# Two transformer layers on eight cores: another order in the head, and sums of squares from ScalarE's accumulator

## The chip, the cores and the metric

The kernel runs on the eight cores of one Trainium2 chip. Each core works on two of sixteen sequences and never talks to another. The metric is the device time in microseconds of the slowest core, and lower is better. A core has a matrix engine (TensorE, PE in the profile), a vector engine (VectorE, DVE), a scalar engine for activations and copies (ScalarE, ACT), a general engine (GpSimd, POOL), and a queue from which all loads are issued (SyncE, SP).

## The reference

x has 16 sequences of 256 tokens by 256 channels. Layer 0 is conditioned by a small network on `cond`, layer 1 by another one. Both have 16 heads of 16 channels.

```python
# layer 0
tp = swiglu(cond @ w_t1 + b_t1) @ w_t2 + b_t2
shift1, scale1, shift2, scale2 = split(tp, 4)
rms(x, g) = x * rsqrt(mean(x * x) + EPS) * g
h = rms(x, g1) * (1 + scale1) + shift1
q, k, v = split(h @ w_qkv + b_qkv, 3);  q, k = rope(q), rope(k)
x = x + (softmax(q k^T / 4) v) @ w_ao + b_ao
h = rms(x, g2) * (1 + scale2) + shift2
a, gate = split(h @ w_fc + b_fc, 2);  x = x + (a * silu(gate)) @ w_fo + b_fo
# layer 1
mod = silu(cond) @ ada_w.T + ada_b          # shift, scale, gate, twice
h = layernorm(x) * (1 + scale) + shift      # mean and variance
x = x + gate * (masked attention(h) @ proj_w.T + proj_b)
x = x + gate * (gelu(h' @ fc1_w.T + fc1_b) @ fc2_w.T + fc2_b)
```

## The kernel before

Every engine's instructions are written out by hand, in four tables of steps named `place.kind.number` (`ORDER`). The place has a stream letter, the layer and the sequence: `c` is the conditioning, `a` what comes before the attention (norm, q/k/v, rows, their transposes, scores for the row maxima), `b` the attention proper (exponentials, values, projection), `f` and `g` the feed-forward part, `w` the splitting of the feed-forward weights of layer 0 into two 16-bit parts. Each engine takes its table strictly from the top. Engines wait for one another by semaphores, inside the steps. SP's loads stand in a list of their own, in the `sync` block.

The head, up to the first score, goes like this. `c00.t1` is the first conditioning product (L836, 128 columns), `t1e` copies it, `t1t` transposes it, `t1b` adds the bias, `t1tanh` (ACT) and `t1act` (DVE, L603 to L605) make `act_wide`. `c00.t2` is the second product (L836, 256 columns; its weights lie in the buffers `rope_c` and `rope_s`). `t2e`, `t2t` and `mods0` turn it into scales and shifts. In parallel `a00.stats` (DVE, L650 to L664: two bn_stats, two bn_aggr, two products, one sum), `pow` (GpSimd, L411), `rstd` and `norm` (DVE, L682) normalise x0; `turn_x` (L893) transposes, `h` (L481, L719) scales. `a00.qkv.0` to `.3` (L902) give q and k of two token tiles and then v. `qk` (ACT, L485) and `v` (L492) evict. The rotary step is `cos` (DVE, L745), `sin` (GpSimd, L454, two instructions for each tile: even and odd) and their sum `qkr` (DVE, L750). `hi` (ACT, L507) writes the high 16-bit parts and `rows` (DVE, L766) the low ones. `turn.0` to `.3` (L961) transpose k and q, `keep.0` to `.3` (ACT L516, DVE L779) evict them, and `score` (L974) begins. `smax` (L783) are the row maxima that pace this part. `ada` is the 384-wide conditioning product of layer 1 on TensorE. `warm` is a dummy matmul on zeros (L848). `xb` (GpSimd, L443) adds the output bias to the residual and needs `b_row`. `whi` (ACT, L472) and `wlo` (GpSimd, L424) split a piece of the feed-forward weights that was loaded into `probs` (pieces 0 and 1) or `w_fc` (2 and 3). `bias` (GpSimd, L415 and L417) splits the qkv bias, for which the first qkv matmul waits.

Of the kernel before, what the change touches and what calls it, by code (L numbers as in the profile page):

```python
# [56 lines left out]
def scored(n):  # L57
# [11 lines left out]
        b00.st.1 c00.adat.0 a00.score.8 b00.st.2 a00.score.9 a00.turn.5 b00.st.3 a00.score.10 b00.st.4
        a00.score.11 b00.st.5 a00.score.12 b00.values.0 b00.st.6 a00.score.13 a00.turn.6 c00.warm.0 b00.st.7  # L70
        a00.score.14 a00.score.15 c00.warm.0 b00.st.8 b00.st.9 b00.values.1 a00.turn.7 c00.warm.0 b00.st.10
        b00.st.11 b00.st.12 b00.st.13 b00.values.2 b00.st.14 b00.st.15 a01.turn_x.0 c00.gates.0 b00.values.3
        a01.qkv.0 b00.heads.0 a01.qkv.1 b00.on_turn.0 b00.on_turn.1 c00.warm.0 c00.warm.0 b00.proj.0
# [4 lines left out]
        a01.score.9 a01.turn.5 f00.fc.7 b01.st.2 b01.st.3 a01.score.10 a01.score.11 a01.score.12 f00.fo.0
        a01.score.13 b01.st.4 b01.st.5 b01.values.0 a01.turn.6 a01.score.14 a01.score.15 b01.st.6 b01.st.7
        f00.fo.1 b01.st.8 b01.st.9 b01.values.1 b01.st.10 b01.st.11 a01.turn.7 f00.fo.2 f00.fo.3 b01.st.12  # L80
        b01.st.13 b01.values.2 b01.st.14 b01.st.15 b01.values.3 a10.turn_x.0 b01.heads.0 b01.on_turn.0
        b01.on_turn.1 b01.proj.0 b01.proj.1 a10.qkv.0 a10.qkv.1 a10.qkv.2 a10.qkv.3 a10.turn.0 a10.turn.1
        a10.turn.2 f01.turn_x.0 a10.turn.3 a10.score.0 a10.score.1 f01.fc.0 f01.fc.1 a10.score.2 a10.score.3
        a10.score.4 f01.fc.2 a10.score.5 f01.fc.3 a10.turn.4 f01.fc.4 a10.score.6 a10.score.7 b10.st.0
        b10.st.1 f01.fc.5 a10.score.8 a10.score.9 b10.st.2 b10.st.3 f01.fc.6 f01.fc.7 a10.turn.5
        a10.score.10 a10.score.11 f01.fo.0 a10.score.12 a10.score.13 f01.fo.1 a10.turn.6 a10.score.14
        a10.score.15 f01.fo.2 f01.fo.3 b10.st.4 b10.st.5 b10.values.0 b10.st.6 b10.st.7 a10.turn.7 b10.st.8
        b10.st.9 b10.values.1 a11.turn_x.0 b10.st.10 b10.st.11 a11.qkv.0 b10.st.12 b10.st.13 a11.qkv.1
        a11.qkv.2 a11.qkv.3 a11.turn.0 a11.turn.1 a11.turn.2 b10.values.2 a11.turn.3 a11.score.0 b10.st.14
        b10.st.15 a11.score.1 a11.score.2 a11.score.3 b10.values.3 a11.score.4 a11.score.5 b10.heads.0  # L90
        a11.turn.4 a11.score.6 a11.score.7 b10.on_turn.0 b10.on_turn.1 b10.proj.0 b10.proj.1 a11.score.8
        a11.score.9 a11.turn.5 b11.st.0 b11.st.1 a11.score.10 b11.st.2 b11.st.3 a11.score.11 b11.st.4
        b11.st.5 b11.values.0 b11.st.6 b11.st.7 a11.score.12 a11.score.13 a11.turn.6 f10.turn_x.0 b11.st.8
        b11.st.9 a11.score.14 b11.values.1 a11.score.15 b11.st.10 b11.st.11 f10.fc.0 a11.turn.7 f10.fc.1
        b11.st.12 b11.st.13 b11.values.2 b11.st.14 b11.st.15 f10.fc.2 b11.values.3 f10.fc.3 b11.heads.0
        b11.on_turn.0 b11.on_turn.1 b11.proj.0 b11.proj.1 f10.fo.0 f10.fo.1 f10.fo.2 f10.fo.3 g11.turn_x.0
        g11.fc.0 g11.fc.1 g11.fc.2 g11.fc.3 g11.fo.0 g11.fo.1 g11.fo.2 g11.fo.3
    """,
    "DVE": """
        c00.wide.0 c00.t1e.0 c00.t1b.0 c00.silu.0 a00.stats.0 c00.t1act.0 a00.rstd.0 c00.t2e.0 a00.norm.0  # L100
        a00.norm.1 c00.mods0.0 a00.h.1 c00.mods0.1 a00.cos.0 a00.cos.1 a00.qkr.0 a00.rows.0 a00.qkr.1
        a00.rows.1 a00.keep.1 a00.keep.3 c00.adae.0 a00.smax.0 a00.smax.1 a00.smax.2 a00.smax.3 a00.slots.0
        a00.smax.4 a00.smax.5 a00.smax.6 a00.smax.7 a00.slots.1 a00.smax.8 a00.smax.9 a00.smax.10
        a00.smax.11 a00.slots.2 a00.smax.12 a00.smax.13 a00.smax.14 a00.smax.15 a00.slots.3 a01.stats.0
        c00.mods1.0 a01.rstd.0 a01.norm.0 a01.norm.1 a01.h.1 a01.cos.0 b00.on.0 b00.on.1 c00.gates.0
        a01.cos.1 b00.res.0 b00.res.1 f00.stats.0 a01.qkr.0 a01.rows.0 a01.qkr.1 f00.rstd.0 f00.norm.0
        f00.norm.1 a01.rows.1 f00.h.1 f00.hlo.0 a01.keep.1 a01.keep.3 a01.smax.0 f00.silu.0 f00.hid.0
        a01.smax.1 a01.smax.2 f00.silu.1 f00.hid.1 a01.smax.3 f00.silu.2 f00.hid.2 a01.slots.0 a01.smax.4
        a01.smax.5 f00.silu.3 f00.hid.3 f00.silu.4 f00.hid.4 a01.smax.6 a01.smax.7 a01.slots.1 f00.silu.5
        f00.hid.5 a01.smax.8 a01.smax.9 f00.silu.6 f00.hid.6 a01.smax.10 a01.smax.11 a01.slots.2 a01.smax.12  # L110
        a01.smax.13 f00.silu.7 f00.hid.7 a01.smax.14 a01.smax.15 a01.slots.3 f00.res.0 f00.res.1 a10.stats.0
        a10.rstd.0 a10.norm.0 a10.norm.1 a10.h.1 b01.on.0 b01.on.1 b01.res.0 b01.res.1 f01.stats.0
        a10.rows.0 f01.rstd.0 f01.norm.0 f01.norm.1 a10.rows.1 a10.keep.1 f01.h.1 f01.hlo.0 a10.keep.3
        a10.smax.0 a10.smax.1 f01.silu.0 f01.hid.0 a10.smax.2 f01.silu.1 f01.hid.1 a10.smax.3 a10.slots.0
        f01.silu.2 f01.hid.2 a10.smax.4 a10.smax.5 f01.silu.3 f01.hid.3 a10.smax.6 f01.silu.4 a10.smax.7
        f01.hid.4 a10.slots.1 f01.silu.5 f01.hid.5 a10.smax.8 a10.smax.9 f01.silu.6 f01.hid.6 a10.smax.10
        f01.silu.7 a10.smax.11 f01.hid.7 a10.slots.2 a10.smax.12 a10.smax.13 a10.smax.14 a10.smax.15
        a10.slots.3 f01.res.0 f01.res.1 a11.stats.0 a11.rstd.0 a11.norm.0 a11.norm.1 a11.h.1 a11.rows.0
        a11.rows.1 a11.keep.1 a11.keep.3 a11.smax.0 a11.smax.1 a11.smax.2 a11.smax.3 a11.slots.0 a11.smax.4
# [8 lines left out]
        c00.t1tanh.0 c00.tanh.0 a00.h.0 a00.qk.0 a00.qk.1 a00.v.0 a00.hi.0 w00.whi.0 a00.hi.1 a00.keep.0
        w00.whi.1 a00.keep.2 w00.whi.2 a00.keep.4 b00.exp.0 b00.exp.1 b00.exp.2 a00.keep.5 b00.exp.3
        b00.exp.4 w00.whi.3 b00.exp.5 b00.exp.6 a00.keep.6 b00.exp.7 b00.exp.8 b00.exp.9 b00.evict.0  # L130
        a00.keep.7 b00.exp.10 b00.exp.11 b00.exp.12 b00.exp.13 b00.exp.14 b00.exp.15 a01.h.0 b00.evict.1
        a01.qk.0 b00.o.0 b00.o.1 a01.qk.1 a01.v.0 a01.hi.0 a01.hi.1 a01.keep.0 f00.h.0 a01.keep.2 f00.tanh.0
        f00.tanh.1 f00.tanh.2 f00.tanh.3 f00.tanh.4 a01.keep.4 f00.tanh.5 f00.tanh.6 b01.exp.0 b01.exp.1
        a01.keep.5 f00.tanh.7 b01.exp.2 b01.exp.3 b01.exp.4 b01.exp.5 b01.exp.6 b01.exp.7 a01.keep.6
        b01.exp.8 b01.exp.9 b01.evict.0 b01.exp.10 a01.keep.7 b01.exp.11 b01.exp.12 b01.exp.13 b01.exp.14
        b01.exp.15 b01.evict.1 b01.o.0 a10.h.0 b01.o.1 a10.hi.0 a10.hi.1 a10.v.0 a10.keep.0 a10.keep.2
# [994 lines left out]
```

## Time and profile before

| | us |
|---|---|
| three runs, median | 225.16 (223.38 to 237.4) |
| the profiled execution | 223.58 |
| its spans, fastest and slowest core | 217.6 and 221.5 (core 4) |
| busy on core 4: TensorE, VectorE, ScalarE, GpSimd | 187.9, 138.2, 109.3, 38.0 |

The span of a core runs from its first to its last instruction. A page or a timeline is of one core; times in it count from that core's own start. Busy TensorE time contains the dummy matmuls.

### The profile page before, as it was taken

The numbers are of one execution on the slowest core, as the hardware profiler recorded it, in microseconds if no ns is written. First come the engines' busy times: TensorE is split into PE (matmuls) and PEld (weight loads), VectorE is DVE, ScalarE is ACT, GpSimd is POOL, SyncE is SP. The second block draws the span as 40 slices with busy tenths as digits, with TensorE's granted clock in tenths as the row PEclk, the third lists the DMA queues.
The fourth block names the chain that finished last, engine by engine and source line by source line (L and its number), as shares of the span: only waits on it lengthen the run. The fifth ranks groups of instructions, "written<-read, shape, count | busy, mean of one in ns | idle before, by whom it ended". The sixth has DMA issues, their size and how long they took to land.

```text
span 221.5 us, 3618 instructions; the slowest of 8 cores (217.6 to 221.5 us)
## 1 busy us (share of the span) xinstructions
PE 187.9 (85%) x1373; PEld 116.4 (53%) x1373; DVE 138.2 (62%) x367; ACT 109.3 (49%) x209; POOL 38.0 (17%) x42
## 2 busy tenths in 40 slices
...
DMA packets 7314, 13.15 MB, mean 59 GB/s; under 512 B 1272, under 2 KB 4860, under 8 KB 7298
## 3 DMA queue, kind: packets, MB, share of 16 engines
...
## 4 chain that ended last, share of the span: by engine, by line
PE 59%; DVE 15%; ACT 8%; DMA 7%; issue 5%; SPq 4%; POOL 1%; POOLq 0%; ACTq 0%; DVEq 0%
PE pF L1059 10%; PE pS L902 8%; DMA b_row<-in_b_row 7%; PE pF L922 7%; PE pV L1001 7%; DVE neg_max L783 5%; PE pX L989 5%; SPq L337 4%; PE pT L902 3%; PE pF L902 3%; PE pS L961 3%; ACT probs L525 2%; PE pS L974 2%; PE pX L902 2%; PE pX L1067 2%
## 5 line engine op out<-in xcount | busy, mean ns | idle before, releaser
L525 ACT ACTIVATE probs<-pX 128x512 f32<-128x512 f32 x64 | 35.5, 599 | 15.1 <-PE pX L989 14.9
L783 DVE TENSOR_REDUCE neg_max<-pS 128x2 f32<-128x512 f32 x44 | 29.5, 684 | 2.8 <-PE pS L974 2.2
L1059 PE MATMUL pF<-w_fo,hidden 128*128 128x256 f32 x96 | 22.5, 386 | 0.0
L1059 PEld LDWEIGHTS pF<-w_fo,hidden 128*128 128x128 f32 x96 | 17.7, 190 | 3.6 <-issue 1.0
L989 PE MATMUL pX<-qT,kT 64*128 64x256 f16 x128 | 16.7, 273 | 2.3 <-ACT probs L525 1.1
L1001 PE MATMUL pV<-probs,v_ones 128*32 128x256 f32 x256 | 17.1, 385 | 1.1 <-ACT probs L525 0.9
L902 PE MATMUL pS<-w_qkv,h_a 128*128 128x512 f32 x32 | 15.9, 618 | 0.0
L974 PE MATMUL pS<-kT,qT 64*128 64x256 f16 x88 | 14.5, 273 | 1.5 <-DVE neg_max L783 0.8
L443 POOL TENSOR_TENSOR xb<-x,gate 128x512 f32<-128x512 f32 x4 | 5.1, 1272 | 62.4 <-DVE x L703 62.4
L538 ACT ACTIVATE hidden<-pF,half_gate_b 128x256 f32<-128x256 f32 x16 | 7.6, 474 | 12.8 <-PE pF L922 12.8
L783 DVE TENSOR_REDUCE neg_max<-pT 128x2 f32<-128x512 f32 x20 | 13.7, 683 | 0.0
L922 PE MATMUL pF<-h_hi,w_fc_hi 128*128 128x256 f16 x64 | 12.3, 275 | 1.0 <-ACT h_f L481 0.4
L989 PEld LDWEIGHTS pX<-qT,kT 64*128 64x128 f16 x128 | 5.8, 94 | 12.5 <-ACT probs L525 4.6
L922 PE MATMUL pF<-h_lo,w_fc_hi 128*128 128x256 f16 x64 | 12.2, 273 | 0.1
L922 PE MATMUL pF<-h_hi,w_fc_lo 128*128 128x256 f16 x64 | 12.2, 273 | 0.0
L516 ACT ACTIVATE qT<-pT 128x512 f16<-128x512 f16 (+1 forms) x12 | 8.9, 743 | 6.3 <-PE pT L961 6.1
L848 PE MATMUL pF<-idle 128*128 128x512 f16 x35 | 10.9, 407 | 1.0 <-DVE idle L564 1.0
L961 PE MATMUL pS<-id,k_rows 128*128 128x128 f16 x64 | 5.4, 242 | 7.2 <-DVE k_rows L766 7.2
L1001 PEld LDWEIGHTS pV<-probs,v_ones 128*32 128x32 f32 x256 | 6.7, 109 | 7.4 <-issue 2.3
L481 ACT ACTIVATE h_a<-pS,mods 128x256 f32<-128x256 f32 x5 | 2.8, 563 | 14.9 <-PE pS L893 14.9
L961 PEld LDWEIGHTS pS<-id,k_rows 128*128 128x128 f16 x64 | 4.4, 108 | 9.9 <-DVE k_rows L766 9.7
L411 POOL TENSOR_TENSOR rs_a<-rs_a,minus_half 128x2 f32<-128x2 f32 x5 | 3.5, 707 | 34.9 <-DVE rs_a L664 34.7
...
## 6 DMA issues: line engine op xcount, KB each, us to landing
w_fc<-in_fc SPq DMA_DIRECT2D x4, 512.0 KB, 12.2
w_fo<-in_fo SPq DMA_DIRECT2D x2, 1024.0 KB, 12.4
...
probs<-in_fc SPq DMA_DIRECT2D x2, 512.0 KB, 18.4
gate<-gates_dram SPq DMA_DIRECT2D x2, 512.0 KB, 4.4
probs<-in_t SPq DMA_DIRECT2D x1, 512.0 KB, 6.5
rope_c<-in_t SPq DMA_DIRECT2D x1, 512.0 KB, 7.4
```

Of the source, the lines that this page charges most:

```text
L337: sp.dma_start(dst, src).then_inc(sem(signal), 16)
L516: act.activation(dst, src, ACT.Copy).then_inc(sem(f"a_keep{n}"), 1)
L525: act.activation(probs[:, n % PRING].rearrange("p k t -> p (k t)"), pX[n % 2][:, :], ACT.Exp, scale=SCALE).then_inc(sem("b_exp"), 1)
L783: dve.tensor_reduce(neg_max[:, t, 2 * p + e:2 * p + e + 3:2], tiles(use_bank(("score", n))[:, :]), AX.X, ALU.max, negate=True).then_inc(se ...
L848: pe.matmul(pF[1][:, :], idle[:], idle[:].unsqueeze(1).to_broadcast([P, 4, P]), start=True, stop=True)
L902: ins = pe.matmul(dst, l, r, start=(n == 0), stop=(n == len(pairs) - 1))
L922: ins = pe.matmul(dst, w[:, k, cols], moving[:, k], start=(first and k == 0), stop=(last and k == KT - 1))
L961: ins = pe.transpose(dst[:, i * P:(i + 1) * P], rows.rearrange("p h c -> p (h c)"), id16[:])
L974: ins = pe.matmul(use_bank(("score", n))[:, i * TOK:(i + 1) * TOK], qT[s][rows, p + i, t * P:(t + 1) * P], kT[s][rows, p + i], start=True, ...
L989: ins = pe.matmul(pX[n % 2][:, k * TOK:(k + 1) * TOK], kT[s][rows, n // 2, k * P:(k + 1) * P], qT[s][rows, n // 2], start=True, stop=True)
L1001: ins = pe.matmul(pV[32 * j:32 * j + 32, (n % 2) * TOK:(n % 2 + 1) * TOK], v_ones[s][:, k, h], probs[:, h % PRING, k], start=(k == 0), sto ...
L1059: ins = pe.matmul(pF[t][:, 0:D], hid["f"][:, k, t * P:(t + 1) * P], weights["fo", layer][:, k], start=(k == 0), stop=(k == HT - 1))
```

## The change

Four things are edited. SP loads the two bias rows and x0 ahead of t2's weights. In the first sequence of layer 0 the odd sines of the rotary step are made by DVE, the even ones still by GpSimd (`a00.sin.0` and `.1` in both tables). All layer 0 norms take the sum of squares from ACT's accumulator (`squares`, two ACTIVATE Square over 256 columns), and `stats` is one DVE instruction there. And all four tables have a new order; the diff shows one line of two of them.

```diff
 ORDER = {
     "PE": """
-        c00.warm.0 c00.t1.0 c00.warm.0 c00.warm.0 c00.t1t.0 c00.t2.0 c00.warm.0 c00.t2t.0 a00.turn_x.0
+        c00.warm.0 c00.t1.0 c00.warm.0 c00.t1t.0 c00.warm.0 c00.warm.0 c00.warm.0 c00.warm.0 c00.warm.0
...
     "Pool": """
-        a00.pow.0 c00.bias.0 b00.xb.0 b01.xb.0 a00.sin.0 a00.sin.1 w00.wlo.0 w00.wlo.1 w00.wlo.2 w00.wlo.3
+        c00.bias.0 a00.pow.0 a00.sin.0 a00.sin.1 w00.wlo.0 w00.wlo.1 a01.pow.0 b00.xb.0 w00.wlo.2 w00.wlo.3
...
+        sums = {st: sb(f"sums_{st}", [P, TT]) for st in "af"}
...
+        def sin_parts(t, e):
+            halves = [ap[:, t].rearrange("p (h i two) -> p h i two", i=HD // 2, two=2) for ap in (rope_s, qk32)]
+            sin = rope[:, t, HD + 8 * e:HD + 8 * e + 8].unsqueeze(1).to_broadcast([P, 2 * HEADS, HD // 2])
+            return halves[0][:, :, :, e], halves[1][:, :, :, 1 - e], sin
...
             load(w_t1, a["t1"].rearrange("(k p) n -> p k n", p=P), "t1_in")
-            for k in range(KT):
-                load(w_t2[k], a["t2"][k * P:(k + 1) * P, :], f"t2_{k}_in")
-            load_x(0)
-            for k in range(KT):
-                load_rows("qkv", 0, k, 0, 3 * D)
-
             sp.wait_ge(sem("bias_cleared"), 1)
             for r in 0, ROWS // 2:
                 load(bias32[r:r + 2], a["b_qkv"], "bias_in")
+            load_x(0)
+            for k in range(KT):
+                load(w_t2[k], a["t2"][k * P:(k + 1) * P, :], f"t2_{k}_in")
+            for k in range(KT):
+                load_rows("qkv", 0, k, 0, 3 * D)
...
-                    for e in range(2):
-                        sin = rope[:, n, HD + 8 * e:HD + 8 * e + 8].unsqueeze(1).to_broadcast([P, 2 * HEADS, HD // 2])
-                        pool.tensor_tensor(dst[:, :, :, e], xp[:, :, :, 1 - e], sin, ALU.mult).then_inc(sem("a_sin"), 1)
+                    for e in range(2 if job else 1):
+                        pool.tensor_tensor(*sin_parts(n, e), ALU.mult).then_inc(sem("a_sin"), 1)
...
+                elif kind == "squares":
+                    if stream == "a":
+                        act.wait_ge(sem(f"x{s}_in"), 16)
+                    else:
+                        act.wait_ge(sem("b_done"), TT * s + n + 1)
+                    after(act, f"{stream}_var", s)
+                    after(act, f"{stream}_turned", KT * s)
+                    act.activation(xn[stream][:, n], source[stream, 0][s][:, n], ACT.Square,
+                                   accum_out=sums[stream][:, n:n + 1]).then_inc(sem(f"{stream}_squares"), 1)
...
-                if (st, layer) == ("a", 0):
-                    dve.wait_ge(sem(f"x{s}_in"), 16)
-                elif st == "a":
+                if layer == 0:
+                    dve.wait_ge(sem(f"{st}_squares"), TT * (s + 1))
+                    dve.tensor_scalar(rs[st][:, 1], sums[st][:], 1.0 / D, EPS[0], ALU.mult, ALU.add).then_inc(
+                        sem(f"{st}_var"), 1)
+                    return
+                if st == "a":
...
+                elif kind == "sin":
+                    dve.wait_ge(sem("rope_in"), 16)
+                    dve.wait_ge(sem("t2_mm"), 1)
+                    dve.wait_ge(sem("a_qk"), TT * job + n + 1)
+                    dve.tensor_tensor(*sin_parts(n, 1), ALU.mult).then_inc(sem("a_sin_odd"), 1)
```

On TensorE, from the first conditioning product to the second, before and then after (`cond_wide` and `act_wide` are the inputs of t1 and t2, `cond_rows` the copy that is transposed, `idle` the dummy):

```order
L836 MATMUL pX<-probs,cond_wide 32x128 x8
L848 MATMUL pF<-idle 128x512 x2
L842 MATMUL pX<-id,cond_rows 128x128
L836 MATMUL pX<-rope_c,act_wide 32x256 x4
L836 MATMUL pX<-rope_s,act_wide 32x256 x4
```

```order
L856 MATMUL pX<-probs,cond_wide 32x128 x8
L868 MATMUL pF<-idle 128x512
L862 MATMUL pX<-id,cond_rows 128x128
L868 MATMUL pF<-idle 128x512 x7
L856 MATMUL pX<-rope_c,act_wide 32x256 x4
L856 MATMUL pX<-rope_s,act_wide 32x256 x4
```

Seven dummy matmuls stand between the transpose of t1 and t2 now.

On GpSimd, from its start-up to the second sequence's sines, before and then after (`rs_a` is the norm's power, `bias` the bias split, `xb` the residual addition, `rope_s` a sine, `w_fc_lo` a weight split):

```order
L411 TENSOR_TENSOR rs_a<-rs_a,minus_half 128x2
L415 CAST bias<-bias 64x768
L417 TENSOR_TENSOR bias<-bias 32x768
L443 TENSOR_TENSOR xb<-x_0,b_row 128x512
L443 TENSOR_TENSOR xb<-x_1,b_row 128x512
L454 TENSOR_TENSOR rope_s<-qk,rope 128x256 x4
L424 TENSOR_TENSOR w_fc_lo<-probs,w_fc_hi 128x1024 x2
L424 TENSOR_TENSOR w_fc_lo<-w_fc,w_fc_hi 128x1024 x2
```

```order
L422 CAST bias<-bias 64x768
L424 TENSOR_TENSOR bias<-bias 32x768
L418 TENSOR_TENSOR rs_a<-rs_a,minus_half 128x2
L458 TENSOR_TENSOR rope_s<-qk,rope 128x256 x2
L431 TENSOR_TENSOR w_fc_lo<-probs,w_fc_hi 128x1024 x2
L418 TENSOR_TENSOR rs_a<-rs_a,minus_half 128x2
L450 TENSOR_TENSOR xb<-x_0,b_row 128x512
L431 TENSOR_TENSOR w_fc_lo<-w_fc,w_fc_hi 128x1024 x2
```

The bias split is first, two sines instead of four come next, and both residual additions are behind the first two weight splits.

On ACT, from the eviction of v to the first exponential, before and then after:

```order
L492 ACTIVATE v_ones<-pT 128x32x16
L507 ACTIVATE q_rows<-rope_c 128x32x16
L507 ACTIVATE k_rows<-rope_c 128x16x32
L472 ACTIVATE w_fc_hi<-probs 128x1024
L507 ACTIVATE q_rows<-rope_c 128x32x16
L507 ACTIVATE k_rows<-rope_c 128x16x32
L516 ACTIVATE kT<-pS 128x8x128
L472 ACTIVATE w_fc_hi<-probs 128x1024
L516 ACTIVATE qT<-pT 128x8x128
L472 ACTIVATE w_fc_hi<-w_fc 128x1024
L516 ACTIVATE qT<-pS 128x2x2x128
```

```order
L506 ACTIVATE v_ones<-pT 128x32x16
L521 ACTIVATE q_rows<-rope_c 128x32x16
L521 ACTIVATE k_rows<-rope_c 128x16x32
L521 ACTIVATE q_rows<-rope_c 128x32x16
L521 ACTIVATE k_rows<-rope_c 128x16x32
L476 ACTIVATE w_fc_hi<-probs 128x1024
L530 ACTIVATE kT<-pS 128x8x128
L530 ACTIVATE qT<-pT 128x8x128
L476 ACTIVATE w_fc_hi<-probs 128x1024
L530 ACTIVATE qT<-pS 128x2x2x128
```

One weight piece stands ahead of the first keep and one behind the second; the third and fourth moved to the end of this sequence's exponentials.

## Rows read from the trace of the kernel before

**Rows 1.** Spans and mean granted TensorE clock of cores 0, 3 and 4.

```profile
core 0: 217.6 us, clock 1.000
...
core 3: 218.8 us, clock 1.000
core 4: 221.5 us, clock 0.985
```

**Rows 2.** Timeline of core 0: start, duration, engine, line, operation [idle before <- releaser].

```profile
9.10 0.42 PE L842 MATMUL pX<-id,cond_rows 128*128 128x128 f32 x1
...
10.72 3.47 SPq L337 DMA_DIRECT2D probs<-in_fc  x2
12.42 0.75 DVE L650 BATCH_NORM_STATS2 bn_a<-x 128x6 f32<-128x256 f32 x2 [1.83 <-DMA x<-in_x]
...
13.97 0.16 DVE L603 TENSOR_SCALAR t_act<-t_tanh 128x4 f32<-128x4 f32 x1
...
14.75 1.08 PE L836 MATMUL pX<-rope_c,act_wide 128*32 128x256 f32 x8 [5.23 <-DVE act_wide L605]
...
20.25 0.60 PE L902 MATMUL pS<-bias,sel 64*128 64x512 f16 x1
...
22.90 0.60 ACT L485 ACTIVATE qk<-pS 128x512 f32<-128x512 f32 x1 [3.69 <-PE pS L902]
...
23.59 1.71 DVE L745 TENSOR_TENSOR rope_c<-qk,rope 128x512 f32<-128x512 f32 x1 [3.62 <-issue]
24.71 4.19 POOL L454 TENSOR_TENSOR rope_s<-qk,rope 128x256 f32<-128x256 f32 x4
...
28.33 0.63 ACT L507 ACTIVATE q_rows<-rope_c 128x512 f16<-128x512 f32 x1
...
30.91 0.63 ACT L507 ACTIVATE q_rows<-rope_c 128x512 f16<-128x512 f32 x1 [0.48 <-DVE rope_c L750]
...
32.10 1.06 DVE L766 TENSOR_TENSOR q_rows<-rope_c,q_rows 128x256 f16<-128x256 f32 x1 [1.22 <-ACT k_rows L507]
...
35.83 0.27 PE L974 MATMUL pS<-kT,qT 64*128 64x256 f16 x1 [0.54 <-ACT qT L516]
```

**Rows 3.** Timeline of core 3.

```profile
16.80 2.05 DVE L682 TENSOR_SCALAR xn_a<-x,rs_a 128x256 f32<-128x256 f32 x2
...
37.12 0.27 PE L974 MATMUL pS<-kT,qT 64*128 64x256 f16 x1 [0.54 <-ACT qT L516]
```

**Rows 4.** Timeline of core 4, up to the first score.

```profile
11.33 2.79 SPq L337 DMA_DIRECT2D probs<-in_fc  x2
...
25.65 2.48 POOL L443 TENSOR_TENSOR xb<-x,b_row 128x512 f32<-128x512 f32 x2 [8.31 <-DMA b_row<-in_b_row]
...
32.80 1.03 PE L961 MATMUL pS<-id,k_rows 128*128 128x128 f16 x8 [5.32 <-DVE k_rows L766]
...
39.57 0.27 PE L974 MATMUL pS<-kT,qT 64*128 64x256 f16 x1 [0.27 <-ACT qT L516]
```

**Rows 5.** Stretch of core 4: busy by engine, granted clock, DMA share, GB/s.

```profile
32.00:38.00 6.00, 5.20 (x39) 2.89 (x40) 3.18 (x6) 3.90 (x5) 3.90 (x2) 0.50 0.41 150
```

**Rows 6.** Timeline of core 4, later: sequence 1's first transposes, and b01's.

```profile
72.16 0.62 PE L961 MATMUL pS<-id,k_rows 128*128 128x128 f16 x8 [1.56 <-DVE k_rows L766]
...
109.80 0.44 PE L1019 MATMUL pV<-id,oT 128*128 128x128 f32 x2 [0.81 <-DVE oT L800]
```

**Rows 7.** Groups by line and shape on core 4's ACT: busy us, mean ns.

```profile
L516 ACT ACTIVATE kT<-pS 128x1024 f16<-128x1024 f16 x4 | 4.0, 1012 | 0.0
...
L552 ACT ACTIVATE hidden<-xs 128x512 f32<-128x512 f32 x4 | 2.5, 644 | 0.0
...
L472 ACT ACTIVATE w_fc_hi<-probs 128x1024 f16<-128x1024 f32 x2 | 2.1, 1042 | 0.0
```

**Rows 8.** DMA issues, KB each, us to landing: the first of core 4, the second of core 0.

```profile
probs<-in_fc SPq DMA_DIRECT2D x2, 512.0 KB, 18.4
...
probs<-in_fc SPq DMA_DIRECT2D x2, 512.0 KB, 15.3
```

More of the change, by code:

```diff
@@ L69 @@
[L69 to L73, printed above, removed]
@@ L78 @@
[L78 to L82, printed above, removed]
@@ L83 @@
[L83 to L97, printed above, removed]
+        f00.fc.3 a01.turn.4 f00.fc.4 a01.score.6 a01.score.7 b01.st.0 b01.st.1 a01.score.8 f00.fc.5 f00.fc.6
@@ new lines @@
+        a01.score.9 b01.st.2 b01.st.3 a01.turn.5 f00.fc.7 a01.score.10 a01.score.11 b01.st.4 b01.st.5
+        a01.score.12 b01.values.0 a01.score.13 b01.st.6 b01.st.7 a01.turn.6 f00.fo.0 b01.st.8 b01.st.9
+        b01.values.1 a01.score.14 a01.score.15 b01.st.10 b01.st.11 f00.fo.1 f00.fo.2 a01.turn.7 f00.fo.3
+        b01.st.12 b01.st.13 b01.values.2 b01.st.14 b01.st.15 b01.values.3 a10.turn_x.0 b01.heads.0 a10.qkv.0
+        b01.on_turn.0 a10.qkv.1 b01.on_turn.1 b01.proj.0 b01.proj.1 a10.qkv.2 a10.qkv.3 a10.turn.0
@@ L98 @@
     """,
     "DVE": """
[L100 to L119, printed above, removed]
@@ L125 @@
-        g11.arg.2 g11.arg.3 g11.hid.2 g11.hid.3 g11.res.0 g11.res.1
+        c00.silu.0 c00.wide.0 c00.t1e.0 c00.t1b.0 c00.t1act.0 a00.stats.0 a00.rstd.0 a00.norm.0 c00.t2e.0
+        a00.norm.1 c00.mods0.0 a00.h.1 a00.cos.0 c00.mods0.1 a00.sin.0 a00.cos.1 a00.sin.1 a00.qkr.0
+        a00.rows.0 a00.qkr.1 a00.rows.1 a00.keep.1 c00.adae.0 a00.keep.3 a00.smax.0 a00.smax.1 a00.smax.2
+        a00.smax.3 a00.slots.0 a00.smax.4 a00.smax.5 a00.smax.6 a00.smax.7 a00.slots.1 a00.smax.8 a00.smax.9
+        a00.smax.10 a00.smax.11 a00.slots.2 a00.smax.12 a00.smax.13 a00.smax.14 a00.smax.15 a00.slots.3
```

112 lines of the change are left out of this document (72 added, 40 removed).

## The prediction

> **What bounds the kernel now.** I read the spans of the cores first: core 4, the slowest, takes 221.5 us, cores 0 and 3 take 217.6 and 218.8 [rows 1]. The execution took 223.58 us, 2.1 above the slowest span. Then the timelines of these three cores up to the first score matmul of layer 0, sequence 0 (L974). It starts at 35.83 us on core 0, 37.12 on core 3, 39.57 on core 4 [rows 2 to 4]. From there to the end it is 181.8, 181.7 and 181.9 us. So the head (all before the first score) sets each core's span, and it is the part that the change rewrites. I price head and rest apart.
>
> Head, core 0 [rows 2]. The second conditioning product, t2 (L836, 256 wide), starts at 14.75, released by act_wide, not by its weights. act_wide is late because DVE's static order has the norm statistics of x0 in front: these wait for x0 until 12.42, and only at 13.97 does the first step of t1act run. Its input comes from the transpose at 9.10. Behind t2 come its transposes, turn_x and, at 20.25, the first qkv matmul. Then the rotary step: GpSimd's odd and even sines take 4.19 us for four instructions and start at 24.71, though the first q/k eviction began at 22.90; DVE's cosine took 1.71 us beside GpSimd's residual addition. hi.0 on ACT starts at 28.33, hi.1 at 30.91, the first score at 35.83.
>
> Core 4 is worse: GpSimd sat 8.31 us until b_row landed at 25.65, did two residual additions (2.48 us), only then the sines. TensorE idled 5.32 us until 32.80, and then eight transposes took 1.03 us [rows 4]. The granted clock was 0.50 of full speed there, the 1.2 GHz level, for some 6 us [rows 5]; the same eight took 0.62 us later in the program [rows 6].
>
> **The change, head, worked on core 0.** SP's order: bias_cleared is long set when SP gets there, so the two bias loads cost only their issue; x0 now is ahead of t2. Bytes up to the end of t2 are unchanged but for 12 KB, so t2's second half lands about where x0 landed, 12.4 us, and x0 lands earlier.
> t2: needs t1act, which now stands ahead of the statistics in DVE's table. t1's transpose at 9.10 took 0.42, then come five or six small DVE and ACT steps; that of t1act took 0.16 [rows 2], and I count 0.2 each with its hand-over: 10.7. So t2 starts at 12.4, released by its own weights: 2.3 us earlier. Seven dummy matmuls are put ahead of it (about 3 us at the lower clock from 9.5 to 12.5), so they are hidden by the transfer and are not late by more than 0.1.
> Norm: ACT squares x0 in two instructions. No ACT square of 256 columns is shown; 512 columns took 0.644 [rows 7], so 0.3 to 0.65 each, I take 0.5. One DVE step, GpSimd's power and three DVE steps follow, for which I count 1.6 us. x0 should be in by about 10.5, so the norm is done at about 13.2, inside t2. Costed at nothing, hidden by t2's transfer; if x0 landed at 12.4 as before, the norm would end at 15.0, and turn_x would be some 0.5 late. The wait for x0 is on ACT now, with only h.0 queued behind it; DVE's new wait for the squares has rstd, norm.0 and t2's copy behind it, all due after 12.4.
> After t2 the chain to the first qkv took 5.5 us (14.75 to 20.25). It loses three dummies behind turn_x, and the bias split on GpSimd, which on core 3 ran beside the two norm multiplies, and these took 2.05 us [rows 3], is over before. It gains two dummies ahead of t2's transposes. Bounds 4.2 to 5.2 us; I take 4.7. First qkv at 17.1, 3.1 us earlier than 20.25.
> Rotary: the first q/k eviction comes 2.65 us behind the first qkv (20.25 to 22.90) and I count 2.2 more for the second: 19.8 and 22.0, the latter done at 22.6. Then DVE does one cosine and one odd sine, GpSimd one even sine. A sine was 4.19/4 = 1.05 us on GpSimd; on DVE unseen, so 0.35 to 1.05, I take 0.5. cos.1 and sin.1 done at 24.0 to 24.6 and the add at 25.1. Half the sines moved away saves about 2 us of GpSimd, but DVE carries 1.0 of it. ACT's v eviction waits for all four qkv steps and ends at 24.8, so both come together: hi.0 at 25.0. That is 3.3 earlier than 28.33, hence the split of the sines itself returns only 0.2 on core 0.
> hi.1 follows 2.6 us later (30.91 less 28.33): 27.6, done 28.7. The second rows step on DVE no longer runs beside a GpSimd split of weights (1.06 us there [rows 2]; I count half), so the second k transposes start at about 29.4. TensorE does ada before the first k transposes now: no more than 3.3 us (1.5 times t2's two groups of 1.08) behind the last qkv step at 24.1, so done by 27.4 and covered, since 29.4 and keep.0 decide. On ACT whi.0 (1.04 us [rows 7]) now stands between hi.1 and keep.0, and keep.2 directly behind keep.0 with whi.1 moved back; a keep takes 1.01 [rows 7]: 28.7 + 1.0 + 1.0 + 1.0 = 31.7. **First score 31.8, 4.0 us earlier on core 0.**
> whi.0 needs its fc piece: issue 10.72 plus 15.3 is 26.0 on core 0, but 11.33 plus 18.4 is 29.7 on core 4 [rows 2, 4, 8]. There keep.2 ends at 32.8, score 32.9: 6.7 us earlier than 39.57. On core 3 I get 32.0 to 32.5. b_row is out of the path, as xb stands behind the sines and the first two weight splits. TensorE gets ada in front of turn.0 and seven dummies between turn.0 and turn.1, so its idle stretch falls to 1 to 2 us and the step down to 1.2 GHz should go. Slowest core: 32.9 + 181.8 = 214.7.
>
> **The rest.** Sums of squares on ACT: each of the three later layer 0 norms loses on DVE about 1.4 us (all that stands between 12.42 and 13.97, less one step of 0.16 [rows 2]) and puts 1.0 on ACT. DVE's saving is on the path only where nothing else hides it. In sequence 1 (a01) ACT is full; whi.2 and whi.3 are moved out of its exponentials and squares moved in, 2.1 against 1.0 us, nothing gained by the end of the exponentials. The late whi pushes GpSimd's wlo.2 and wlo.3 ahead of a01's sines, which start about 1.7 us later than before; DVE's qkr.0 is now early enough for that, and TensorE's stop of 1.56 us before that turn [rows 6] shortens: I count 0.5 gained, bounds -0.8 (loss) to 1.5. At a10, qkv steps are put between the heads and the on transposes, where TensorE idled 0.81 us before the first [rows 6]: 1.0 gained, bounds 0 to 1.2. Other moved scores and fc steps: -1.5 to +1.5, I take 0. Rest: 1.5 earlier, bounds -2.3 to +4.2.
>
> **Sum:** 214.7 - 1.5 = 213.2 span, plus 2.1 = 215.3. Late steps of the clock on single cores (cores that the rows do not show can be the slowest) add a little: **215.5 us**, 8.1 below the profiled execution, 9.7 below the median of 225.16.
>
> GpSimd and DVE side by side is where a rule speaks against the change. The row shows DVE's cosine at 1.71 us beside GpSimd [rows 2]. The Trainium skill, "SBUF — State Buffer", section "Who interferes with whom", says that a DVE tensor_tensor with both inputs in SBUF contends with GpSimd's reads, and the loser waits for the whole instruction. The trace agrees with it there. Read strictly, it leads to the serial rival below and its time; the forecast lets the two overlap, as DVE has 0.4 us to spare before the v eviction is done.
>
> **Rivals.**
> 1. *Serial rotary.* DVE and GpSimd take turns, so a tile takes a cosine (0.66, which is 1.71 less a sine) and two sines of 1.05 in turn. From the second eviction at 22.6 the add is done at 26.1, hi.0 1.0 later than I have it: 216.5. For it: the 1.71 us. Against: whi.0's transfer hides part of it on slow cores.
> 2. *The head waits for transfers.* t2 and the fc pieces land later than before: queues interleave, and core 4's late pieces show how far (26.0 against 29.7). Then t2 starts 1 us later and whi.0 holds keep.0 for 2 more: 218.5 us. Same if x0 gains nothing by its place.
> 3. *The rest gives back.* Squares, whi and wlo meet at a01 and f00: the f norm waits for ACT behind hi.0, sines behind wlo.3, and the moved scores cost; +2.3 instead of -1.5: 219.3.
> 4. *The rest gives more*, its upper bound of 4.2: 212.8 us.
> 5. *Slower than before.* Longer TensorE stops at a01, b01 and a10 each pass what core 4 shows as enough for the lower clock (5.32 us idle), while now they are 1.56 and 0.81. Core 4's stretch at 0.50 lasted some 6 us, so up to 3.0 where TensorE bounds. A stop that grows so costs 4.0 (5.3 less some 1.3) and 3.0 of slow clock, 7.0 in all; one leaves a gain, two turn it: 215.5 + 14.0 = 229.5 us. It decides from a sum of 8.1 us on.
> 6. *The change does not do what it says:* x0 and t1act earlier but t2 still released as before: 2.3 us of the head lost, 217.8.
>
> **Chances.** Forecast 0.50 (own range 213.8 to 217.5); serial 0.12; transfers 0.13; rest gives back 0.10; gives more 0.09; slower 0.03; not as said 0.03. All cases but the last two and single late clock steps lie in 211.8 to 219.8, which I take as the range. About 2% is what a measurement here can tell from no change: below 220.7 counts as faster. Faster 0.88, within 2% 0.09, slower 0.03.
>
> **What would show it.** In the changed profile: t2 released by its weights near 12.4; first qkv near 17; no GpSimd wait for b_row before the sines; first score at 31.5 to 33 on every core, granted clock full around it; from there to the end 179 to 182 us. Wrong would be: whi.0 waiting long for its piece, DVE cosines of over 1.2 us with a late add, or a longer rest.

## The result: 213.84 us, 3.6% faster

| | before | after |
|---|---|---|
| median of four runs, us | 224.27 (220.49 to 237.4) | 213.84 (213.63 to 214.51) |
| the profiled execution | 223.58 | 213.93 |
| its slowest span | 221.5 (core 4) | 212.2 (core 2) |
| first score matmul, cores 0 to 7 | 34.9 to 39.6 | 29.4 to 31.1 |
| from there to the end, mean of the cores | 182.0 | 180.0 |

The ratio of the times is 0.964, with a 95% interval of 0.953 to 0.975. All ratios are of undisturbed runs alone (before has 223.38 and 220.49 here): left out, in times and in stages, are two runs each of experiments 4, 7 and 12, one of 9, and one die of the profile of 7. Measured beside the experiments, before had medians of 221.3 to 222.7, and the changed kernel was not measured again there. So a difference of an experiment from 213.84 is only good to about 1 us, and stages are compared as well as times.

Timeline of core 0 after, head, to be set against [rows 2]:

```profile
8.86 3.19 PE L868 MATMUL pF<-idle 128*128 128x512 f16 x7
...
9.89 0.40 ACT L485 ACTIVATE xn_a<-x 128x256 f32<-128x256 f32 x1
...
10.20 0.19 ACT L485 ACTIVATION_READ_ACCUMULATOR xn_a<-x 128x1 f32 x1
...
11.98 0.64 PE L856 MATMUL pX<-rope_c,act_wide 128*32 128x256 f32 x8
...
13.46 0.34 DVE L693 TENSOR_SCALAR xn_a<-x,rs_a 128x256 f32<-128x256 f32 x1
...
13.88 0.60 PE L913 MATMUL pS<-id,xn_a 128*128 128x128 f32 x4
...
15.44 0.37 PE L922 MATMUL pS<-bias,sel 64*128 64x512 f16 x1 [0.96 <-ACT h_a L495]
...
21.23 0.96 DVE L762 TENSOR_TENSOR rope_s<-qk,rope 128x256 f32<-128x256 f32 x1
...
22.54 0.60 ACT L506 ACTIVATE v_ones<-pT 128x512 f32<-128x512 f32 x1 [1.95 <-PE pT L922]
23.03 0.62 ACT L521 ACTIVATE q_rows<-rope_c 128x512 f16<-128x512 f32 x1
...
25.60 0.63 ACT L521 ACTIVATE q_rows<-rope_c 128x512 f16<-128x512 f32 x1 [1.43 <-DVE rope_c L770]
```

t2 starts 2.8 us earlier than before and its first group takes 0.64 us instead of 1.08. The first qkv matmul is at 15.44 instead of 20.25, hi.0 follows the v eviction directly, and the first score is at 29.87. On core 4 ACT now waits 0.20 us for the weight piece, and the first score is at 30.17 instead of 39.57 [rows 4]:

```profile
27.14 1.06 ACT L476 ACTIVATE w_fc_hi<-probs 128x1024 f16<-128x1024 f32 x1 [0.20 <-DMA probs<-in_fc]
...
30.17 0.27 PE L994 MATMUL pS<-kT,qT 64*128 64x256 f16 x1 [0.38 <-ACT qT L530]
```

The rest is best read on core 5, whose clock was 1.000 in both profiles. From the first score to that of sequence 1 it takes 37.14 us (37.71 before); from there to a10's turn_x 28.68 (29.55); from that to a10's first score 13.97 (15.28); to the end 99.38 (99.15). Together 2.5 us less. Three of the starts that this is read from, after, core 5:

```profile
67.17 0.28 PE L994 MATMUL pS<-kT,qT 64*128 64x256 f16 x1
...
95.85 0.75 PE L913 MATMUL pS<-id,xn_a 128*128 128x128 f32 x4
...
109.82 0.27 PE L994 MATMUL pS<-kT,qT 64*128 64x256 f16 x1
```

Single late steps of the clock give some of it back: the slowest core, 2, has two (columns as in [rows 5]; 0.72 and 0.84 are the granted clock).

```profile
36.00:42.00 6.00, 5.53 (x50) 2.12 (x45) 4.57 (x11) 3.77 (x8) 0.00 (x0) 0.72 0.00 2
...
165.00:175.00 10.00, 10.00 (x93) 5.24 (x86) 4.71 (x14) 7.11 (x15) 0.00 (x0) 0.84 0.01 2
```

### The profile page after: what moved, and what is told of

Read it like the earlier page. It is cut to its first block, busy times and chain, and to the rows that moved or that the text cites. A ratio compares the mean times of both kernels' runs of the same rounds, so it can differ in the third digit from the quotient of the medians.

```text
span 212.2 us, 3614 instructions; the slowest of 8 cores (209.2 to 212.2 us)
## 1 busy us (share of the span) xinstructions
PE 186.3 (88%) x1373; PEld 116.2 (55%) x1373; DVE 135.6 (64%) x341; ACT 112.7 (53%) x225; POOL 37.1 (18%) x40
## 4 chain that ended last, share of the span: by engine, by line
PE 64%; DVE 11%; ACT 11%; issue 5%; POOL 5%; DMA 3%; SPq 0%; ACTq 0%; DVEq 0%; POOLq 0%
PE pF L1079 10%; PE pF L942 10%; PE pS L922 8%; PE pV L1021 7%; PE pX L1009 5%; ACT probs L539 4%; PE pF L922 4%; DVE neg_max L803 3%; DMA probs<-in_t 3%; PE pS L994 3%; PE pT L922 2%; PE pS L981 2%; POOL w_fc_lo L431 2%; POOL rope_s L458 2%; PE pX L1087 2%
## 5 line engine op out<-in xcount | busy, mean ns | idle before, releaser
L539 ACT ACTIVATE probs<-pX 128x512 f32<-128x512 f32 x64 | 35.6, 601 | 15.5 <-PE pX L1009 15.2
L803 DVE TENSOR_REDUCE neg_max<-pS 128x2 f32<-128x512 f32 x44 | 29.4, 684 | 5.8 <-PE pS L994 5.1
L1009 PE MATMUL pX<-qT,kT 64*128 64x256 f16 x128 | 19.5, 283 | 2.8 <-ACT probs L539 1.1
L1021 PE MATMUL pV<-probs,v_ones 128*32 128x256 f32 x256 | 18.5, 410 | 1.1 <-ACT probs L539 0.9
L994 PE MATMUL pS<-kT,qT 64*128 64x256 f16 x88 | 16.0, 285 | 1.6 <-DVE neg_max L803 0.9
L1009 PEld LDWEIGHTS pX<-qT,kT 64*128 64x128 f16 x128 | 6.5, 95 | 13.6 <-ACT probs L539 6.9
L803 DVE TENSOR_REDUCE neg_max<-pT 128x2 f32<-128x512 f32 x20 | 13.6, 682 | 0.1
L942 PE MATMUL pF<-h_hi,w_fc_hi 128*128 128x256 f16 x64 | 12.4, 275 | 0.6 <-ACT h_f L495 0.4
L868 PE MATMUL pF<-idle 128*128 128x512 f16 x35 | 10.2, 420 | 1.0 <-DVE idle L578 1.0
L495 ACT ACTIVATE h_a<-pS,mods 128x256 f32<-128x256 f32 x5 | 2.8, 563 | 12.5 <-PE pS L913 7.8
L922 PE MATMUL pT<-w_qkv,h_a 128*128 128x256 f32 x32 | 9.0, 405 | 0.0
L994 PEld LDWEIGHTS pS<-kT,qT 64*128 64x128 f16 x88 | 5.4, 96 | 6.6 <-DVE neg_max L803 3.3
## 6 DMA issues: line engine op xcount, KB each, us to landing
w_fo<-in_fo SPq DMA_DIRECT2D x2, 1024.0 KB, 13.2
w_qkv<-in_qkv SPq DMA_DIRECT2D x4, 384.0 KB, 10.4
```

The lines of the kernel that those rows point to most:

```text
L539: act.activation(probs[:, n % PRING].rearrange("p k t -> p (k t)"), pX[n % 2][:, :], ACT.Exp, scale=SCALE).then_inc(sem("b_exp"), 1)
L803: dve.tensor_reduce(neg_max[:, t, 2 * p + e:2 * p + e + 3:2], tiles(use_bank(("score", n))[:, :]), AX.X, ALU.max, negate=True).then_inc(se ...
L868: pe.matmul(pF[1][:, :], idle[:], idle[:].unsqueeze(1).to_broadcast([P, 4, P]), start=True, stop=True)
L922: ins = pe.matmul(dst, l, r, start=(n == 0), stop=(n == len(pairs) - 1))
L942: ins = pe.matmul(dst, w[:, k, cols], moving[:, k], start=(first and k == 0), stop=(last and k == KT - 1))
L994: ins = pe.matmul(use_bank(("score", n))[:, i * TOK:(i + 1) * TOK], qT[s][rows, p + i, t * P:(t + 1) * P], kT[s][rows, p + i], start=True, ...
```

## The experiments

The cuts from the code are abridged: steps in between are left out, and (x7) stands for seven of the same.

**1. The dummies ahead of t2.**

```diff
-c00.t1t.0 c00.warm.0 (x7) c00.t2.0
+c00.t1t.0 c00.t2.0
```

> The changed kernel without the seven dummy matmuls between the transpose of t1 and t2; all else as changed. Theory A (the dummies set TensorE's pace): without them t2's two groups take 1.08 us each again instead of 0.64, turn_x about 1.1 instead of 0.60, and the stretch from t2 to the first qkv matmul grows from 3.5 to 4.5 or more; first score 1.0 to 1.5 us later, time 215.0 (214.6 to 215.5). Theory B (the shorter stretch comes from the order behind t2 and from the bias split that is over earlier): the stretch stays at 3.5 to 3.8 us and the time at 213.8 plus or minus 0.3.

Measured: 215.53 us, ratio 0.974 (0.971 to 0.978). TensorE on core 0:

```profile
11.53 1.08 PE L856 MATMUL pX<-rope_c,act_wide 128*32 128x256 f32 x8 [1.90 <-DMA rope_s<-in_t]
12.35 1.11 PE L856 MATMUL pX<-rope_s,act_wide 128*32 128x256 f32 x8
13.40 1.46 PE L868 MATMUL pF<-idle 128*128 128x512 f16 x3
...
16.69 0.37 PE L922 MATMUL pS<-bias,sel 64*128 64x512 f16 x1 [0.86 <-ACT h_a L495]
```

Theory A, and more than it asked. t2 comes when its weights land, but at before's slower pace, 1.08 us a group, and t2 to first qkv takes 5.2 to 5.4 us on every core instead of 3.5 (4.1 on core 6, whose t2 still ran at 1.08). On cores 3 and 6 the first qkv group, too, took 3.58 and 3.46 us instead of 1.98, and the first score came 16.2 and 16.1 us behind the first qkv instead of 14.4. So the 0.64 us of t2 after is the dummies' work.

**2. All first sines on GpSimd.**

```diff
-a00.sin.0 a00.sin.1        (DVE's table)
-for e in range(2 if job else 1):
+for e in range(2):
```

> The changed kernel with all four sines of the first sequence on GpSimd; all else as changed. Theory A (the v eviction, not the rotary step, releases hi.0 now, so the split returns nothing or up to the forecast's 0.2 us): hi.0 starts where it does now, right behind the v eviction, and the time is 213.8 to 214.1. Theory B (the split is worth its size): hi.0 waits for the add, starts 0.8 to 1.5 us later, time 214.6 to 215.3.

Measured: 214.18 us, ratio 0.969 (0.963 to 0.975), and from the first qkv matmul to the first score 14.43 us on core 0, as after (14.43). Theory A: splitting the sines is worth nothing here.

**3. The load order of before.**

```diff
-bias32, x0, t2, qkv
+t2, x0, qkv, bias32
```

> The changed kernel with SP's loads in the order of before (x0 behind t2's weights, the two bias rows behind the qkv weights). Theory A (x0's and the bias rows' place is what made the norm and the split hide inside t2): x0 lands near 12.4, the norm ends near 15.5 instead of 13.8, turn_x and the first qkv matmul come 1.7 to 2.5 us later, time 216.0 (215.3 to 216.6). Theory B (the bytes are the same, only the order of steps matters): t2 starts up to 0.8 earlier, first qkv within 0.5 of now, time 213.5 to 214.3.

Measured: 221.50 us; ratio to before 1.001 (0.998 to 1.003). The whole gain is gone, far beyond both theories. GpSimd and DVE, core 0:

```profile
14.51 0.82 POOL L423 CAST bias<-bias 64x768 f16<-64x768 f32 x1 [9.87 <-DMA bias<-in_b_qkv]
15.40 1.63 POOL L425 TENSOR_TENSOR bias<-bias 32x768 f16<-32x768 f32 x1
17.11 0.71 POOL L419 TENSOR_TENSOR rs_a<-rs_a,minus_half 128x2 f32<-128x2 f32 x1
...
17.85 0.16 DVE L683 TENSOR_TENSOR rs_a<-rs_a 128x2 f32<-128x2 f32 x1 [4.67 <-POOL rs_a L419]
```

The changed GpSimd table has the bias split ahead of x0's power. With late bias rows the power waits, TensorE idles 4.4 us behind t2, and the first qkv group takes 3.78 us at the lower clock (granted clock 0.66 from 18 to 24 us on this core, 0.50 to 0.68 on all eight). I had priced the transfer and not what is queued behind it.

**4. That queue undone.** As 3, with GpSimd's power ahead of the bias split.

```diff
-c00.bias.0 a00.pow.0
+a00.pow.0 c00.bias.0
```

> The changed kernel with SP's loads in the order of before and, unlike the run before it with that load order, GpSimd's power ahead of the bias split, as before. Theory A (most of the 7.7 us of that run were the power queued behind the bias split, which waited for its rows until 14.5, and the clock step that followed from TensorE's idle 4.4 us): the norm ends near 15.2, turn_x comes near 15.3, the bias split is done at 17.0 and releases the first qkv matmul at 17.0 to 17.5; TensorE stays at its full pace; 215.6 (215.0 to 216.4). Theory B (the late transfers themselves cost it): over 218.

Measured: 217.75 and 220.14 us, spans of 212.5 to 218.0, ratio 0.984 (0.971 to 0.996); the size stays rough. Between the theories and nearer B: of the 7.7 us that experiment 3 lost, 1.4 and 3.8 come back, half at best. DVE of core 0 shows a cause that neither theory named:

```profile
14.75 0.87 DVE L694 TENSOR_SCALAR xn_a<-x,rs_a 128x256 f32<-128x256 f32 x1
15.55 0.15 DVE L589 TENSOR_TENSOR tp<-pX,b_col 128x8 f32<-128x8 f32 x1
15.73 1.48 DVE L630 SCALAR_TENSOR_TENSOR mods<-tp,b_col 128x4 f32<-128x4 f32 x1
17.13 0.16 DVE L632 COPY mods<-tp 128x4 f32<-128x4 f32 x1
```

A step on 128x4 values, 0.17 us after, takes 1.48. It ends at 17.2, when GpSimd's bias subtraction (15.55 for 1.63 us) ends. The two norm multiplies that took 2.05 us before [rows 3] and 0.69 after look like the same thing: GpSimd's bias subtraction ran beside them. DVE and TensorE of core 6, the slowest:

```profile
16.47 1.48 DVE L686 SCALAR_TENSOR_TENSOR rs_a<-rs_a 128x2 f32<-128x2 f32 x1
```

```profile
18.73 0.44 PE L863 MATMUL pX<-id,cond_rows 128*128 128x128 f32 x2 [4.30 <-DVE cond_rows L596]
...
21.08 3.78 PE L923 MATMUL pS<-w_qkv,h_a 128*128 128x512 f32 x4
```

Here x0 came so late that the bias split held a step of the norm itself. TensorE idled 4.30 us, and the first qkv group ran at the lower clock, 0.61 from 18 to 24 us. That is what sets the cores apart: on cores 0 and 5 the clock stayed at 1.00 there and the spans are 212.5 and 212.6 us, some 3 us over after's, while on the other six it read 0.50 to 0.75, and five of them took 215.0 us and more.

**5. x0's place alone:** bias rows first, x0 behind t2's weights.

```diff
-bias32, x0, t2, qkv
+bias32, t2, x0, qkv
```

> The changed kernel with x0 loaded behind t2's weights as before, the bias rows still first. Theory A (the late bias rows, with GpSimd's bias split beside VectorE's small steps, were most of the cost of the old load order; x0's place costs what it lands later): x0 in at 11.6 to 13.6, turn_x 1.0 to 2.0 later than 13.9, first score 1 to 2 us later, time 215.0 (214.3 to 216.0). Theory B (x0's place is the whole cost): 217 or more.

Measured: 216.28 us, ratio 0.977 (0.972 to 0.981), turn_x at 15.4 to 16.5, first score at 31.4 to 34.1. Between the theories, nearer A. On cores 1, 5 and 6 the score came 16.1 us behind the first qkv matmul instead of 14.4, with their mean clock at 0.982 (core 5 read 0.72 from 18 to 24 us). So part of the 2.4 us is the clock and not the wait itself.

**6. Before's tables behind the first score,** with bn_stats in the three later layer 0 norms; both residual additions stand behind the second weight split.

> The head of the changed kernel with all four tables of before from the first score on, and the statistics of the three later layer 0 norms on VectorE as before. Theory A (the new order behind the first score gives 1.5 to 2.5 us, as forecast): first score at 29.4 to 31.1 on the cores, from there to the end 181.5 to 182.5, time 215.6 (215.0 to 216.4). Theory B (the whole gain is made in the head, and the rest differs only by single clock steps): time 213.8 plus or minus 0.4.

Measured: 217.35 us, ratio 0.982 (0.980 to 0.985). First score to end: 183.1 to 184.5 us. Theory A in direction, above its range, and longer than before's own 182.0, so this run overstates what the new order and the squares give. DVE and GpSimd of core 5 say why:

```profile
33.00 1.12 DVE L820 SCALAR_TENSOR_TENSOR q_rows<-neg_max,q_rows 128x8 f16<-128x8 f32 x1
...
36.53 0.89 DVE L818 TENSOR_SCALAR q_rows<-neg_max 128x8 f16<-128x8 f32 x1
```

```profile
32.81 2.48 POOL L450 TENSOR_TENSOR xb<-x,b_row 128x512 f32<-128x512 f32 x2
35.25 2.13 POOL L431 TENSOR_TENSOR w_fc_lo<-w_fc,w_fc_hi 128x1024 f16<-128x1024 f32 x1
```

These slots steps take 0.20 and 0.18 us otherwise. Here they end with GpSimd's first addition and with its weight split: 1.6 us. From the first score to the first values product it took 9.76 us (8.42 before, 8.20 after): the 1.3 us too many.

**7. bn_stats in the three later norms,** all orders as changed.

```diff
-a01.squares, f00.squares, f01.squares        (ACT's table)
+dve.bn_stats, dve.bn_aggr, var + mean * mean  (layer 0, but x0)
```

> The changed kernel with bn_stats on VectorE in the three later layer 0 norms and no squares there; its order of everything else is kept. Theory A (the forecast's: VectorE's saving is hidden almost everywhere, the rest gained by its new order): 213.8 to 214.5. Theory B (the rest gained by the shorter norms, 1.4 us less work on VectorE in each of three): 215.5 to 217, with f00's and f01's transposes later by about 1 us each.

Measured: 216.85 and 219.35 us, ratio 0.980 (0.967 to 0.993), which is wide, so the size is read from core 5, whose clock was 0.999: sequence 1's first score comes 38.94 us behind the first (37.14 after) and a10's first score 14.75 behind its turn_x (13.97). Theory B: the three shorter norms carry 2.4 us. The same three starts as in the section on the result, in this run on core 5, whose first score was at 31.05:

```profile
69.99 0.28 PE L1001 MATMUL pS<-kT,qT 64*128 64x256 f16 x1
...
98.66 0.75 PE L920 MATMUL pS<-id,xn_a 128*128 128x128 f32 x4
...
113.41 0.28 PE L1001 MATMUL pS<-kT,qT 64*128 64x256 f16 x1
```

They also show what the order gives alone, with before's norms. Up to sequence 1's first score it loses 1.2 us (38.94 against 37.71). From there to a10's turn_x, where the moved feed-forward and score steps lie, it gains all that the whole change gains (28.67 us, 28.68 after, 29.55 before). At a10 it gains 0.5 (14.75 against 15.28). The squares turn the first loss into a gain and add 0.8 at a10.

**8. The second rotary sum earlier.**

```diff
-a00.qkr.0 a00.rows.0 a00.qkr.1
+a00.qkr.0 a00.qkr.1 a00.rows.0
```

> The changed kernel with the second rotary sum (qkr.1) ahead of the first tile's low parts (rows.0) on VectorE, nothing else. hi.1 waited 1.43 us for that sum on core 2. Theory A (this wait is on the path to the first score): hi.1 directly behind hi.0, the second transposes 1.3 us earlier, first score 1.2 to 1.5 earlier behind the first qkv matmul (13.0 instead of 14.43), time 212.5 (212.2 to 213.2). Theory B (whi.0's weight piece or the keeps hold it): hi.1 earlier, but ACT waits for the piece; first score within 0.5 of now, 213.5 to 214.

Measured: 213.34 us, ratio 0.959 (0.952 to 0.966); first score 13.8 us behind the first qkv. hi.1 comes directly behind hi.0, but the seven dummies between the transposes are now in the way (turn.1 starts 1.97 us behind turn.0 instead of 2.58, as soon as they end). In the stage that is half of Theory A; the time, 0.5 us less, is within what two measurements differ by.

**9. More of the head's order.**

```diff
-DVE: cos.0 mods0.1 sin.0 cos.1 sin.1 qkr.0 rows.0 qkr.1
+DVE: cos.0 mods0.1 sin.0 qkr.0 cos.1 sin.1 qkr.1 rows.0
-ACT: v.0 hi.0 hi.1 whi.0 keep.0 keep.2
+ACT: hi.0 v.0 hi.1 keep.0 keep.2 whi.0
-PE: turn.0 warm (x7) turn.1
+PE: turn.0 warm (x2) turn.1
```

> The changed kernel with another order in the rotary stage: VectorE makes each tile's sum right behind its sine, ACT takes hi.0 ahead of the v eviction and the first weight piece behind both first keeps, five of the seven dummies between the first two transposes are gone. Theory A (order alone holds this stage back): first score 2.0 to 2.5 us earlier behind the first qkv matmul (12.0 to 12.4 instead of 14.43), time 211.7 (211.2 to 212.5). Theory B (what follows is paced by the weight split, since exponentials 4 and on wait for two pieces): the first score comes early, but the stretch from there to the first values product grows from 8.2 to 10 us, time 213.5 to 214.

Measured: 214.06 us, ratio 0.962 (0.952 to 0.972). The first score comes 12.16 us behind the first qkv, 2.3 earlier, and nothing is left of it at the end. The loss is where B put it (10.4 us from the first score to the first values product on core 3, 8.2 after), but not by its mechanism. DVE, GpSimd and TensorE of core 3, and its clock:

```profile
31.07 1.98 DVE L812 SCALAR_TENSOR_TENSOR q_rows<-neg_max,q_rows 128x8 f16<-128x8 f32 x1
```

```profile
28.80 4.20 POOL L431 TENSOR_TENSOR w_fc_lo<-probs,w_fc_hi 128x1024 f16<-128x1024 f32 x2 [6.90 <-ACT w_fc_hi L476]
```

```profile
33.11 0.40 PE L981 MATMUL pS<-id,q_rows 128*128 128x128 f16 x4 [1.43 <-DVE q_rows L812]
```

```profile
36.00:42.00 6.00, 5.89 (x46) 2.39 (x46) 4.14 (x9) 3.94 (x8) 0.00 (x0) 0.50 0.00 1
```

The slots step is blocked until GpSimd's split ends at 33.0, TensorE stops for it, and a stretch at the 1.2 GHz level follows (granted clock 0.50).

**10. One wait against that.**

```diff
 pool.wait_ge(sem("fc0_hi"), n + 1)
+if n == 1:
+    pool.wait_ge(sem("a_max_slots"), 1)
```

> The kernel of the head_order run with one wait added: GpSimd starts the second weight split only when VectorE has written the first group of row maxima (the slots step). There the 128x8 slots instruction took 1.98 us instead of 0.20 because it ended only with GpSimd's two splits (28.80 to 33.00 on core 3), TensorE stopped for 1.43 us and fell to the lower clock behind it. Theory A (that contention is what took the gain back): slots 0.20 us again, first values product 8.2 to 8.5 us behind the first score instead of 10.4, granted clock 0.99 or more, time 211.5 (211.0 to 212.3). Theory B (the exponentials wait for the second split, which is later now): ACT stops before exponential 4, first values product still 9.5 us or more behind the first score, 213.5 to 214.5.

Measured: **211.24 us**, ratio to before 0.954 (0.950 to 0.958): better than both kernels, 2.6 us below the changed one (measured at another time). GpSimd and DVE, core 5:

```profile
31.11 2.12 POOL L433 TENSOR_TENSOR w_fc_lo<-probs,w_fc_hi 128x1024 f16<-128x1024 f32 x1 [0.48 <-DVE q_rows L814]
```

```profile
30.77 0.20 DVE L814 SCALAR_TENSOR_TENSOR q_rows<-neg_max,q_rows 128x8 f16<-128x8 f32 x1
```

Theory A: 0.20 us again, first values product 8.20 us behind the first score on core 5. The wait delays GpSimd by 0.48 us and saves all that 9 lost.

**11. Two moves of the change on the kernel before:** t1act ahead of the statistics, residual additions behind the sines.

> The kernel before with two moves only: t1act ahead of the statistics of x0 on VectorE, and both residual additions behind the sines on GpSimd. Theory A (these two waits are the largest part of the head's gain): t2 near 12.3, sines start right behind the first q/k eviction, first score 3 to 4 us earlier than before on most cores and 6 on a core that waited for b_row, time 217.5 (216.5 to 219.0). Theory B (what comes next is as late: norm behind x0, bias rows, weight splits behind the residual additions): less than 1.5 us gained, 220 or more.

Measured: 225.22 us, ratio 1.016 (1.011 to 1.021), slower than before. Theory B in direction, and worse. DVE and GpSimd of core 5:

```profile
31.75 1.49 DVE L766 TENSOR_TENSOR k_rows<-rope_c,k_rows 128x256 f16<-128x256 f32 x1
33.16 2.63 DVE L750 TENSOR_TENSOR rope_c<-rope_c,rope_s 128x512 f32<-128x512 f32 x1
```

```profile
30.22 2.73 POOL L443 TENSOR_TENSOR xb<-x,b_row 128x512 f32<-128x512 f32 x2
32.91 2.32 POOL L424 TENSOR_TENSOR w_fc_lo<-probs,w_fc_hi 128x1024 f16<-128x1024 f32 x1
```

The additions and the split now hold DVE's low parts and rotary sum: 3.0 us more than the 0.42 and 0.68 these take alone. The first score comes 17.4 to 19.8 us behind the first qkv (15.2 to 16.1 before, but for core 4). Then the clock falls as well: between 30 and 42 us each of the eight cores has a stretch of 6 us at 0.59 to 0.72, where before only core 4 had one.

**12. t1act's move alone,** the additions back in front.

> The kernel before with one move: t1act ahead of the statistics of x0 on VectorE; the residual additions stay ahead of the sines. Theory A (in the run with both moves the residual additions did the harm, since they and the weight split then ran beside VectorE's low parts and rotary sum, 1.49 us and 2.63 us instead of 0.42 and 0.68): low parts and sums at their own length again, time 221.5 (220.5 to 223.0), so t2's 2.5 to 3 us earlier start gives nothing by itself, since the norm and the bias split release the first qkv matmul. Theory B (the move of t1act did it, by TensorE's longer stop behind t2 and the lower clock after it): 223.5 to 225.5.

Measured: 221.84 and 222.21 us, before 222.38. Theory A. t2 starts at 10.7 to 12.5, but the first qkv matmul at 18.9 to 20.5, little ahead of before's 19.3 to 21.1. The norm, which waits for x0 and then runs beside the bias split, still ends at 16.3 to 18.3 (17.4 to 19.6 before). So the additions did the harm in 11.

## Why the prediction held, and where it missed

- *t2 released by its weights near 12.4:* 11.5 to 13.2 on the cores. Right. With the dummies gone the row names the transfer (experiment 1). On core 0 the dummies end just as t2 starts, so they cost something there: rope_s was issued at 3.84 and landed 7.5 us later, at 11.3, and t2 starts at 11.98; in experiment 1 it started 0.1 behind the landing. That is some 0.5 us, where I had at most 0.1.
- *Norm and bias split hidden:* right, the norm ended at 13.8 inside t2's chain. That depended on the load order more than I wrote: 2.4 us for x0's place (5), and all of the gain with late bias rows and the power queued behind their split (3). I bounded a late x0 at 0.5.
- *t2 to first qkv, 4.7 us (4.2 to 5.2):* this term was mis-sized; it took 3.46 (3.44 to 3.46 on seven cores, 4.06 on core 6). I priced the seven dummies as harmless filling, where they set TensorE's pace for t2, its transposes and turn_x: 1.7 us (1).
- *Serial rotary:* DVE and GpSimd did take turns, the odd sine took 0.41 us after waiting and 0.96 with it, and GpSimd's 1.21 to 1.25. The rival's mechanism is real, its price is not paid, since the v eviction was what hi.0 waited for. The forecast's 0.2 us for the split was 0.0 (2). The Trainium skill, "SBUF — State Buffer", section "Who interferes with whom", says that whoever issues first keeps the shared ports for its whole instruction. The rows of 4, 6, 9 and 11 agree: VectorE's steps of 1.48, 1.12, 1.98 and 2.63 us end with GpSimd's instruction or less than their own length behind it.
- *First qkv to first score:* 14.4 us, forecast 14.7. Right.
- *Core 4's weight piece:* forecast at 29.7, landed at 27.1. The second mis-sized term, worth 2.6 us there; I had carried 18.4 us from issue over, the median of two pieces. Now the median is 16.9, and the issue is at 10.48 instead of 11.33. So the first score was 29.4 to 31.1, where I had 31.8 to 32.9.
- *Rest 1.5 shorter:* 2.0 on the mean, 2.5 with a full clock. The size was near and its parts were not, so that is partly luck. *Squares' saving 0* failed: 2.4 us hang on it (7). *Other moved steps 0* failed too: they gain 0.9 us before a10, with either kind of norm. *0.5 at a01* came only with the squares; the order alone loses 1.2 there. In sum the order without them is next to no gain on before's: 181.5 us on core 5 against 181.7. No run has the squares in before's order.
- *Slower, and not as said:* neither came. But 11 and 3 show that subsets of the same change are slower than or equal to before. In 11 GpSimd's work blocks VectorE, which the price list had at the rotary step alone; in 3 the norm's power waits in GpSimd's queue. In both the clock fell on all eight cores, which is the rival's own mechanism, in the head where I had not looked for it.
- *Transfers, rest gives back, rest gives more:* none came. t2 was not late, core 4's piece was waited for 0.20 us, and the rest took 179.1 to 181.2 us.

The head gave some 2 us more than forecast on the slowest core, the rest about 1 us less there (181.2 on core 2, for its two stretches at a low clock), and the execution exceeds the slowest span by 1.7 instead of 2.1. So 213.84 lies 1.7 below 215.5.
